# Local attention layers: projection and FF-up as three products of split operands

**Trace summary.** How to read it: one execution, slowest core, us unless ns; L and a number is a source line. 1 busy time by engine, 2 the same in 40 slices (tenths; PEclk the granted TensorE clock), 3 DMA queues, 4 the chain that set the end, 5 groups by cost and what they waited for, 6 DMA issues and landing times. The chain is left out here.

```text
span 5311.3 us, 143059 instructions
## 1 busy us (share of the span) xinstructions
PE 4908.3 (92%) x59480; PEld 2986.5 (56%) x59480; DVE 4424.3 (83%) x9261; ACT 3628.7 (68%) x6488; POOL 2893.4 (54%) x3441
## 2 busy tenths in 40 slices
PE   6999997999999999999999999999997999968978
PEld 2333333666666666666666666666664555544445
DVE  7998995989999899999899889999985777677665
ACT  2888885777777777777777777777772777745622
POOL 2121003878777777787778777877761111024634
PEclk6999998999999999999999999999996999988989
DMA  0000101000000000000000000000000000000000
GB/s 23 1 1 1 32 5 39 10 10 14 26 10 10 14 26 10 10 17 26 10 10 14 26 10 10 14 10 10 8 4 25 2 2 2 2 15 1 1 1 17
DMA packets 51737, 63.29 MB, mean 12 GB/s; under 512 B 12820, under 2 KB 41258, under 8 KB 50322
## 3 DMA queue, kind: packets, MB, share of 16 engines
q1 hardware_dynamic: 51090, 54.14, 3.4%
HBM read 25.17 MB, written 4.19 MB: 6 GB/s over the span
## 5 line engine op out<-in xcount | busy, mean ns | idle before, releaser
L1488 POOL TENSOR_TENSOR x<-x,b_norm 128x512 f32<-128x512 f32 x768 | 784.5, 1042 | 350.9 <-DVE b_norm L1353 350.8
L1143 PE MATMUL psum<-b_w_vo,b_mixed 128*128 128x128 f32 x6144 | 830.2, 278 | 2.9 <-ACT b_mixed L1242 1.5
L1143 PEld LDWEIGHTS psum<-b_w_vo,b_mixed 128*128 128x128 f32 x6144 | 753.4, 192 | 68.0 <-issue 51.1
L652 DVE TENSOR_REDUCE a_top<-psum 128x1 f32<-128x512 f32 x1024 | 637.5, 682 | 77.9 <-PE psum L471 75.5
L1479 POOL TENSOR_TENSOR x<-x,b_cross 128x256 f32<-128x256 f32 x768 | 559.6, 729 | 186.4 <-DVE b_cross L1337 185.5
L583 ACT ACTIVATE a_prob<-psum 128x512 f32<-128x512 f32 x1024 | 557.1, 606 | 117.9 <-PE psum L487 108.5
L1212 ACT ACTIVATE b_square<-psum 128x512 f32<-128x512 f32 x768 | 465.5, 606 | 162.8 <-DVE b_norm L1345 144.3
L1345 DVE TENSOR_REDUCE b_norm<-b_square 128x8 f32<-128x512 f32 x768 | 514.1, 673 | 61.3 <-ACT b_square L1212 60.8
L1242 ACT COPY b_mixed<-psum 128x512 f32<-128x512 f32 x768 | 409.1, 588 | 223.4 <-PE psum L1128 223.4
L1481 POOL TENSOR_TENSOR x<-x,b_cross 128x256 f32<-128x256 f32 x768 | 559.5, 728 | 0.0
L1333 DVE TENSOR_TENSOR x<-psum,b_table 128x512 f32<-128x512 f32 x768 | 520.5, 678 | 23.1 <-ACT b_square L1212 23.1
(11 more groups left out here) (321 smaller groups left out, 10471.6 us busy)
## 6 DMA issues: line engine op xcount, KB each, us to landing
b_prev<-b_xs_x SPq DMA_DIRECT2D x24, 384.0 KB, 3.5
b_shifted_x<-y SPq DMA_DIRECT2D x24, 224.0 KB, 2.6
b_shifted_f<-y SPq DMA_DIRECT2D x48, 112.0 KB, 2.1
ab<-in_L_ffn_Wqkv SPq DMA_DIRECT2D x3, 1024.0 KB, 7.0
ab<-in_L_ffn_Wqkv SPq DMA_DIRECT2D x6, 512.0 KB, 7.2
ab<-in_L_ffn_Wo SPq DMA_DIRECT2D x6, 512.0 KB, 8.7
b_w_qk<-in_L_ffn_Wqkv SPq DMA_DIRECT2D x3, 1024.0 KB, 7.2
b_prev<-b_xs_x SPq DMA_DIRECT2D x24, 112.0 KB, 3.4
```

What stands on the lines that cost most here:

```text
L652: e.tensor_reduce(top2[i % 2][:, t, c, head:head + 1], banks[n][:, 0:wide], AX.X, ALU.max).then_inc(emptied[n], 1)
L1143: made = e.matmul(banks[n][:, 0:D], mixed[:, h, :], w_vo[l % 2][:, h, :], start=h == 0, stop=h == 2 * PAIRS - 1)
L1488: e.tensor_tensor(rh, rh, bcast(norm[i % 2][:, 1, HPC * c:HPC * (c + 1)], 2, LDIM), ALU.mult).then_inc(sem["scaled"], 1)
```

**Starting point.**

| | before |
|---|---|
| device time, median of 3 | 5325.54 us |
| span of the profiled execution (its own time) | 5311.3 us |
| PE busy | 4908.3 us, 92% |
| DVE busy | 4424.3 us, 83% |
| ACT busy | 3628.7 us, 68% |
| POOL busy | 2893.4 us, 54% |

**Computes.**

```python
def attn_layer(x, Wqkv, qs, ksc, Wo):
    q, k, v = split(x @ Wqkv)                    # 128 -> 3 x 1024, heads of 64
    q, k = l2norm(q) * qs, l2norm(k) * ksc
    q, k = rotated(q, scale), rotated(k, 1 / scale)
    sim = q @ k.T * QK_SCALE                     # own window of 32 keys and the one before
    return (softmax(masked(sim)) @ v) @ Wo

def ffn_layer(x, g, bln, W1, b1, W2, b2):
    a, gate = split(layernorm(x) * g + bln) @ W1 + b1
    return a * gelu(gate) @ W2 + b2

for i in range(6):
    x = attn_layer(shift_tokens(x), ...) + x
    x = ffn_layer(shift_tokens(x), ...) + x
```

**Modification.** The q and k projection and the first feed-forward product no longer take float32 operands. Each operand is split into a high part, rounded to float32r by a copy on ScalarE, and a rest, the float32 value less the high part, made by a subtraction on VectorE. The product becomes three float32r matmuls into one bank: high by high, high by rest, rest by high. Activations are split once for each half sequence (x transposed: copy out of PSUM as before, then one subtraction; the normed input of the feed-forward: the affine step as before, then a copy and a subtraction). Weights are split once a layer: one raw buffer, shared in turn by the q/k weights and the first feed-forward weights, is loaded by DMA, and its parts are written when the last matmul of the layer before on the old parts has ended.

Buffers are regrouped to make room: the probabilities and the rotated projections share eight pieces of x (two and six; before, the rotated ones had eight and four probability buffers were separate), the transposed probabilities have one buffer in place of two, and the normed input holds half a sequence in place of a whole. All times in PIECES and FF_PIECES, and those of the norm, move and place steps, are new.

```diff
-NORM_BEGINS, NORM_STEP, APPLY_BEGINS, APPLY_STEP, BIAS_BEGINS = 2.0, 0.55, 2.0, 0.6, 6.0
-MOVE_X, PLACE_X, MOVE_F, PLACE_F, SHIFT_CUT = 5.0, 12.0, 7.0, 16.5, 112
+NORM_BEGINS, NORM_STEP, APPLY_BEGINS, APPLY_STEP, BIAS_BEGINS = 8.765, 1.266, 10.333, 0.800, 49.998
+MOVE_X, PLACE_X, MOVE_F, PLACE_F, SHIFT_CUT = 1.750, 54.592, 42.751, 62.162, 112
+ROTS = 6
 PIECES = dict(
-    project=(0.29, 2.26, 8.62, 12.22), square=(3.47, 8.24, 10.89, 13.29), rope=(4.23, 10.44, 11.24, 15.80),
...
-    sum=(36.29, 36.51), invert_sum=(36.39, 37.10), weigh=(36.53, 37.46), block=(37.59, 39.49),
...
+    project=(-0.002, 3.321, 8.470, 11.414), square=(-1.301, 5.108, 8.467, 12.070), rope=(1.152, 8.473, 9.866, 13.650),
...
+    sum=(33.308, 34.708), invert_sum=(33.534, 35.014), weigh=(77.530, 77.548), block=(36.490, 37.009),
...
+REST = 0.560
-FF_PIECES = dict(fill=(15.99, 20.10, 24.25), empty=(17.52, 21.35, 24.51))
+FF_PIECES = dict(fill=(15.214, 17.707, 22.975), empty=(14.498, 17.493, 21.387))
...
-            put(begin - 4 * TILES + 3, 0, "load", l)
+            put(begin - 4 * TILES + FF_BEGINS + 4, 0, "load", l)
+        for c, time in enumerate(PIECES["project"]):
+            put(begin - 1 if l else -8, time + 1.2, "part_qk", l, c)
+            put(begin - 1 if l else -8, time + 1.9, "rest_qk", l, c)
...
+        put(begin + 6 if l else 1, FF_PIECES["empty"][2], "part_up", l)
+        put(begin + 6 if l else 1, FF_PIECES["empty"][2] + 1.0, "rest_up", l)
...
-        w_qk = [local.w_qk, sb("w_qk1", [2 * INNER])]
-        w1, w2 = [sb(f"w1_{n}", [2 * FF]) for n in range(2)], [sb(f"w2_{n}", [len(FBLOCKS), D]) for n in range(2)]
+        w_raw, up_raw = local.w_raw, local.w_raw[:, 0:2 * FF]
+        w_qk = [sb(f"w_qk_{part}", [2 * INNER], F32R) for part in ("high", "low")]
+        w1 = [sb(f"w1_{part}", [2 * FF], F32R) for part in ("high", "low")]
...
-        rot, square = part_of_x, [sb(f"square{n}", [BANK])[:, :] for n in range(2)]
+        rot, prob = part_of_x[0:ROTS], [part.rearrange("p (s h k) -> p s h k", s=2, h=HPC) for part in part_of_x[ROTS:8]]
...
+        products = ((0, 0), (0, 1), (1, 0))
...
-        prob = [sb(f"prob{n}", [2, HPC, WINDOW]) for n in range(4)]
-        prob_t = [sb(f"prob_t{n}", [2, 2 * PAIRS, WINDOW]) for n in range(2)]
+        prob_t = sb("prob_t", [2, 2 * PAIRS, WINDOW])
...
-                    e.matmul(banks[n], xst_of(l, b)[:, P * t:P * (t + 1)], w_qk[l % 2][:, BANK * c:BANK * (c + 1)],
-                             start=True, stop=True).then_inc(filled[n], 1)
+                    for m, (part_x, part_w) in enumerate(products):
+                        made = e.matmul(banks[n], xst_of(l, b)[part_x][:, P * t:P * (t + 1)],
+                                        w_qk[part_w][:, BANK * c:BANK * (c + 1)], start=m == 0, stop=m == 2)
+                    made.then_inc(filled[n], 1)
...
-                    e.matmul(banks[n][0:size, :], w1[l % 2][:, FF * part + lo:FF * part + lo + size],
-                             xnt[:, BANK * c:BANK * (c + 1)], start=True, stop=True).then_inc(filled[n], 1)
+                    for m, (part_x, part_w) in enumerate(products):
+                        made = e.matmul(banks[n][0:size, :], w1[part_w][:, FF * part + lo:FF * part + lo + size],
+                                        xnt_parts[part_x][:, :], start=m == 0, stop=m == 2)
+                    made.then_inc(filled[n], 1)
...
+                if kind == ("rest", "turn_x"):
+                    l, b, c = step[1:]
+                    high, low = (part[:, BANK * c:BANK * (c + 1)] for part in xst_of(l, b))
+                    q.wait_ge(sem["high_x"], nth[step])
+                    e.tensor_tensor(low, banks[n], high.bitcast(F32), ALU.subtract).then_inc(emptied[n], 1)
+                if kind == ("rest", "turn_f"):
+                    q.wait_ge(sem["high_f"], half_of(*step[1:]) + 1)
+                    e.tensor_tensor(xnt_parts[1][:, :], xnt[:, :], xnt_parts[0][:, :].bitcast(F32),
+                                    ALU.subtract).then_inc(sem["parted_f"], 1)
...
-                    if i > 1:
-                        at, summed = slot["out", i - 2, 0]
-                        q.wait_ge(filled[at], summed)
-                    e.transpose(prob_t[i % 2][:, :, HPC * c:HPC * (c + 1), :], prob[j % 4][:, :, :, :]).then_inc(sem["blocked"], 1)
+                    if i:
+                        for w in range(WPT):
+                            at, gathered = slot["gather", i - 1, w]
+                            q.wait_ge(filled[at], gathered)
+                    e.transpose(prob_t[:, :, HPC * c:HPC * (c + 1), :], prob[c][:, :, :, :]).then_inc(sem["blocked"], 1)
```

More of the change, by code:

```diff
@@ L806, in local_order @@
             put(*turned, "turn_x", 0, k, c)
+            put(*turned, "rest", "turn_x", 0, k, c)
     for i, (l, b, t) in enumerate(stream):
@@ L850, in local_order @@
                 put(period, FF_PIECES["empty"][at], "empty", *step)
+                if step[0] in ("turn_x", "turn_f"):
+                    put(period, FF_PIECES["empty"][at] + REST, "rest", *step)
                 if step[0] == "up" and step[4:] == (1, len(FBLOCKS) - 1):
@@ L959, in local_stage @@
         b2 = sb("b2", [DEPTH, D])
-        w_qk = [local.w_qk, sb("w_qk1", [2 * INNER])]
-        w1, w2 = [sb(f"w1_{n}", [2 * FF]) for n in range(2)], [sb(f"w2_{n}", [len(FBLOCKS), D]) for n in range(2)]
+        w_raw, up_raw = local.w_raw, local.w_raw[:, 0:2 * FF]
+        w_qk = [sb(f"w_qk_{part}", [2 * INNER], F32R) for part in ("high", "low")]
+        w1 = [sb(f"w1_{part}", [2 * FF], F32R) for part in ("high", "low")]
+        w2 = [sb(f"w2_{n}", [len(FBLOCKS), D]) for n in range(2)]
         w_v, w_o = local.w_v, local.w_o
@@ L967, in local_stage @@
         part_of_x = [flat[:, BANK * n:BANK * (n + 1)] for n in range(8)]
-        rot, square = part_of_x, [sb(f"square{n}", [BANK])[:, :] for n in range(2)]
+        rot, prob = part_of_x[0:ROTS], [part.rearrange("p (s h k) -> p s h k", s=2, h=HPC) for part in part_of_x[ROTS:8]]
+        square = [sb(f"square{n}", [BANK])[:, :] for n in range(2)]
         cross = [sb(f"cross{n}", [BANK])[:, :] for n in range(3)]
@@ L975, in local_stage @@
         by_half = lambda a: a.rearrange("p (h d) -> p h d", h=2)
-        xst = [sb(f"xst{n}", [SEQ]) for n in range(2)]
-        xnt = sb("xnt", [SEQ])
+        xst = [[sb(f"xst_{part}{n}", [SEQ], F32R) for part in ("high", "low")] for n in range(2)]
+        xnt, xnt_parts = sb("xnt", [BANK]), [sb(f"xnt_{part}", [BANK], F32R) for part in ("high", "low")]
+        products = ((0, 0), (0, 1), (1, 0))
         q_t = [sb(f"q_t{n}", [PAIRS, P]) for n in range(2)]
         k_t, mixed = sb("k_t", [PAIRS, 3, P]), sb("mixed", [2 * PAIRS, P])
-        prob = [sb(f"prob{n}", [2, HPC, WINDOW]) for n in range(4)]
-        prob_t = [sb(f"prob_t{n}", [2, 2 * PAIRS, WINDOW]) for n in range(2)]
+        prob_t = sb("prob_t", [2, 2 * PAIRS, WINDOW])
         stat = [sb(f"stat{n}", [3, HPC]) for n in range(4)]
@@ L998, in sync_ @@
                     l = step[1]
[L999 to L1003, removed]
+                    q.wait_ge(sem["parted_up"], l)
+                    e.dma_start(w_raw, ins["L0_ffn_Wqkv"][l, :, 0:2 * INNER]).then_inc(sem["dma_qk"], 16)
                     at, folded = slot["fold", l - 1, 1, 1]
@@ L1008, in sync_ @@
                                 ins["L0_ffn_Wo"][l].rearrange("(c p) d -> p c d", p=P)).then_inc(sem["dma_vo"], 16)
+                if kind == "load_up":
+                    l = step[1]
+                    q.wait_ge(sem["parted_qk"], 4 * (l + 1))
+                    e.dma_start(up_raw, ins["L0_ffn_W1"][l]).then_inc(sem["dma_up"], 16)
                 if kind == "load_ff":
@@ L1228, in scalar_ @@
                     e.copy(to, by_pair).then_inc(emptied[n], 1)
+                if kind == "part_qk":
+                    l, c = step[1:]
+                    columns = slice(BANK * c, BANK * (c + 1))
+                    q.wait_ge(sem["dma_qk"], 16 * (l + 1))
+                    if l:
+                        at, projected = slot["project", tile[l - 1, BATCH - 1, TILES - 1], c]
+                        q.wait_ge(filled[at], projected)
+                    e.copy(w_qk[0][:, columns], w_raw[:, columns]).then_inc(sem["high_qk"], 1)
+                if kind == "part_up":
+                    l = step[1]
+                    q.wait_ge(sem["dma_up"], 16 * (l + 1))
+                    if l:
+                        at, ended = slot[last_up(l - 1, BATCH - 1, CHUNKS - 1)]
+                        q.wait_ge(filled[at], ended)
+                    e.copy(w1[0][:, :], up_raw).then_inc(sem["high_up"], 1)
                 if kind == "exp":
                     c = step[2]
-                    pr = prob[(2 * i + c) % 4]
+                    pr = prob[c]
                     at, shifted = slot["score", i, c]
@@ L1321, in vector_ @@
                     i, (n, use) = step[1], slot.get(step, (None, None))
+                if kind == "rest":
```

(13 more changed lines are left out.)

73 lines of the change are left out of this document (39 added, 34 removed).

**After the run.** About level: a run takes 0.39% less time than it did.

The changed kernel takes 5305.8 us (median of 17 runs, 5286.97 to 5317.4) where the kernel before took 5325.31 us in as many: a ratio of 0.9961, 95% interval 0.9952 to 0.9970. That is some 20 us, not the 110 us of the forecast, and 5,305.8 lies above its range. The profiled execution spans 5288.8 us.

A forecast was written before the change was run, and what follows sets the result against it. TensorE was taken to bound the local layers; some 230 us off it would make VectorE the bound, saving about 120 us. Less 10 us for buffers and weight switches, the forecast was 5,215 us, range 5,125 to 5,290.

The forecast's parts named there:

- The direction: Whole kernel: faster by over 0.5% at a chance of 0.87, within 0.5% at 0.08, slower at 0.05.
- The step that failed: Local layers: VectorE, at 14.7 us per tile, becomes the bound at TensorE's 97%; period 15.1 or 15.2 us, about 120 us saved.
- VectorE's subtractions: Splits of activations and weights on VectorE: 678 ns each, about 86 us in all, 0.45 us per tile.
- TensorE's saving: 768 projections and 288 FF-up products: 0.22 us less each, 0.64 for 0.86 us, some 230 us, 1.2 us per tile.
- The period: Local layers before the change: projections start every 15.8 us per tile or so, 192 tiles, about 3,050 us.
- The buffers: Single transposed-probability and two probability buffers: about ten microseconds of slack; 10 us allowed together with the weight switches.
- The layer changes: Switch of weights at five layer changes: may cost a few us each, within the 10 us shared with the buffers.
- The strongest way to slower: VectorE's transposes wait for the previous tile's gather, the GpSimd chain closes: period 16.0 us, time 5,370 us; slower at 0.05.

**Why the prediction was wrong.**

**The direction held, the size didn't.** The kernel became 0.39% faster (5305.8 us; interval of the ratio 0.9952 to 0.9970) where 110 us, 2%, were forecast. Even that gain can't be put down to the split: the old kernel with only the new tables of times took 5308.08 us, ratio 0.9969 (0.9952 to 0.9986). With the new tables, splits and buffers but one float32 product it took 5370.86 us. So the split products gave 68 us and what they need cost 64 us.

**The step that failed: that the next engine would be kept as full as TensorE had been.** The prediction let VectorE take over as the bound, with 14.7 us of work per tile, and had the period fall to this work divided by TensorE's 97%. The work came out right, 14.6 us per tile, by luck: the subtractions cost more than foreseen, and the new tables took work off VectorE. The share did not. VectorE is busy for 2803.9 of the 3045.8 us between the first and the last projection, 92%, where it was for 90% before. TensorE's idle time there rose from 110 to 251 us and took up 141 of the 171 us of work that it lost. In the changed kernel VectorE waited 64 us for TensorE's scores, 43 for ScalarE's exponentials, 36 for its squares and 23 for its GELU. Shorter projections took time off one of these waits only, that for the squares: it was 84 us with one float32 product in place of the three. The others were 65, 48 and 24 us there.

**The main cause of the outcome** is that VectorE, which comes last now, is kept waiting in a part of the tiles. Counted from VectorE's first maximum of one tile's scores to that of the next, the stage has 191 intervals:

| kernel | no stop, full clock | with a stop | lower clock, no stop |
|---|---|---|---|
| before | 181 of 16.00 us | 8 of 16.83 us | 2 of 17.52 us |
| before, with the new tables | 130 of 15.35 us | 49 of 17.03 us | 12 of 18.64 us |
| changed | 126 of 15.24 us | 50 of 17.01 us | 15 of 17.65 us |
| changed, half of the score matmuls left out | 173 of 15.09 us | none | 18 of 18.73 us |

In 126 intervals the changed kernel does take about the 15.1 or 15.2 us that were forecast. It loses the rest in the other 65: had they taken 15.24 us too, the stage would be 124 us shorter, an estimate, and the forecast was 91 us too low. The first column is no merit of the split, since the new tables alone bring it to 15.35 us.

A stop is this: TensorE runs out of instructions in the middle of the two score steps, which the new tables put next to each other. There are 51 stops of 83.5 us (11 stops of 6.9 us before), each ending 1.19 to 1.58 us after a 16 KB instruction packet has landed, and VectorE waits 64 us in 47 tiles for the maxima of the scores. With half of the score matmuls left out and nothing moved, the stops and that wait were gone and the kernel took 5214.63 us, 83 us less, by luck what the prediction had promised for the whole; some 73 us of it lie in tiles that had held a stop. The Trainium skill, page "Runtime: NRT & Kernel Launch", section "Instruction fetch mechanics", says that instructions come in blocks of 16 KiB and that fetching is mostly hidden; the packet size agrees with this trace, the second part doesn't hold in these 51 stops. No order of steps that was tried had the stops gone without a longer time.

TensorE sets little of the time any longer: with one product in place of three, the rest left out, the kernel took 5313.55 us, no less than with all three. At the full clock and without a stop its tiles were 0.24 us shorter (14.63 against 14.87 us in the same 73), but TensorE idled more and its clock was at the lower level for 328 us in place of 108, and tiles at that level lost as much. That the lower clock made these tiles longer, and not the waits that led to it, isn't shown.

**What VectorE's subtractions cost.** The prediction had 86 us at 678 ns each. They take 114 us. VectorE's busy time rose by only 28 us (4424.3 to 4452.8). The new tables alone had taken 46 us off it (4378.6); where the other 40 us went isn't traced. The 48 that split the projection's input, one operand in PSUM, take 655 ns, about as foreseen; the 48 that split the normed input of the feed-forward, both operands in SBUF, take up to 4,064 ns, 1.2 us on average. The 23 of them that begin beside no GpSimd operation take 620 to 693 ns; the long ones end 0.55 us after GpSimd's operation has ended. With the input left in PSUM all take 626 to 693 ns and the kernel 5278.98 us, ratio 0.9921. This agrees with the Trainium skill, page "SBUF — State Buffer", section "SBUF: two separate sides": VectorE with two inputs in SBUF and GpSimd share a pair of ports, and whichever starts first locks the other out for its whole instruction. The three longest (3,828 to 4,064 ns) lasted over four GpSimd operations in a row, more than the one instruction of that sentence. With all subtractions cut to one column the kernel took 34 us less than the changed one.

**TensorE's saving** was forecast as 230 us and measured as 169 us of busy time; 47 us of busy time went with the new tables alone (4861.4 us), and the three products take 141 us less than one float32 product in the same order. The three products hold it for 0.78 us and not 0.64: the first takes 0.32 us to the next start, the others 0.23, where the prediction took 0.21 for each from the difference of two durations. **The period** of 15.8 us was too short as well: 192 tiles from 874.0 to 3949.7 us are 16.0 us each.

**The buffers** were no danger, as the prediction had it: with the old number of probability, transposed and rotated buffers put back (in a kernel without the rest parts, 5264.8 us) the time was 5266.18 us. **The layer changes**, put at a few us each, cost TensorE no wait for weights in the new order, but 62 us in the old one.

**The strongest way to slower** named the gather and GpSimd closing the loop. It didn't happen in the kernel as changed. Other orders of it were slower, but nothing shows that loop in them. The same kernel with the old times took 5493.64 us, and TensorE's largest wait there was the 62 us for weights; with the first score step moved ahead it took 5592.47 us, and TensorE waited 137 and 132 us for two of ScalarE's copies.

**What to carry to other kernels.**

When an engine at 97% gets less work, don't divide the next engine's work by 97%: take that engine's share as it is before, here 90%, and ask which of its waits the change removes. Here 14.7 us by 90% would have given 16.3 us, no gain over 16.0, and only the wait for the squares was to fall. Compare tile by tile, not only totals: most tiles ran at the forecast's period, and a third lost what they gained. Count the instructions of a series of very small matmuls, not just its time: spread over other steps it runs, in one piece it can outrun the supply of instructions. Give VectorE one operand in PSUM when it works beside GpSimd, and test new tables on the old kernel before the gain is put down to the arithmetic.

**What the runs showed of the hardware that was not expected.**

TensorE's instructions arrive in packets of 16 KB, 256 instructions each, that take 0.9 to 1.8 us, and a series of some 137 pairs of load and matmul in 1.7 us can empty what is at hand; stops last 1.5 us in the median and up to 4.1 us. The longest, of 4.10 and 4.05 us, fell together with some 800 and 1,200 packets of the data queue, and the instruction packet started only in the middle of the stop.

A float32r matmul of 512 columns takes 0.23 us from start to start behind another one and 0.32 us when it is the first, while the eight matmuls of the output step ahead of it take 0.81 us to its start, where in the same order they take 0.89 us ahead of a float32 product.

GpSimd can hold up even a tiny operation of VectorE, and over more than one of its own. With the 30 subtractions of the weights moved to GpSimd, five 128x4 operations of VectorE took 3.3 to 4.5 us where 48 took 0.14 us on average before the move.

TensorE's granted clock was at the lower of its two levels, 1.2 GHz, for 21 us of the local stage before (so little that its mean still reads 1.00), for 108 us in the changed kernel, and for 328 us with one product alone, where it idles most. Past the first 50 us of the stage the changed kernel has 21 such drops, and each came with an idle stretch of TensorE of 1.8 us or more just ahead of it or around its start, nine of them a stop; one stood right behind the 4.05 us stop at 2,002 us, and its matmuls took 632 ns in place of 393.
